# Graph convolution with residual layer norm: four chunks by k tiles at the front, one VectorE operation for layer 2's relu and residuals, and a last block that ends in two halves

### What is the reference?

```python
# x: 4096 x 256, adj: 4096 x 4096 (dense), W1, W2: 512 x 256, all float32
def _graph_conv(feats, adj, W, b):
    agg = adj @ feats
    cat = jnp.concatenate([feats, agg], axis=-1)
    return jax.nn.relu(jnp.einsum('nd,df->nf', cat, W) + b)
h = _graph_conv(x, adj, W1, b1)
g = jax.nn.relu(_graph_conv(h, adj, W2, b2) + h)
out = _layernorm(x + g, axis=-1)          # over the 256 features, eps 1e-5
```

### What does the change do?

- **Front.** `HEAD` goes from 2 to 4: chunks 2 and 3 of the first block are also loaded, split and multiplied by single k tiles. The three weight transfers go from chunks 4, 6, 8 to 6, 8, 10, the first features' from 5 to 8.
- **Residuals of layer 2.** relu(relu(a + b2) + h) + x equals max(a, -b2) + (b2 + h + x), because h is a relu and so never negative. VectorE makes b2 + h + x in SBUF after chunk 13 (`add_residuals`), and one operation per half reads `acc` in PSUM (`residual`), placed after chunk 1 of the next block. ScalarE's evacuation in layer 2 is gone; the next block's products wait for `resid_ready` instead of `act_ready`.
- **Last block.** It stands outside the loop. The products of its last two chunks are made for 256 rows at a time (`aggregate_piece`), and each 256 rows have their own residual, transposes, statistics, power and shift; the pieces' transposes alternate between `back` and `rows` (`tail_tile`). Statistics are combined with `bn_aggr`. Four tiles are normalised and stored each by itself, two stores issued by SyncE, two by ScalarE.

```diff
-    WEIGHTS_AT = {4: 0, 6: 1, 8: 2}
+    WEIGHTS_AT = {6: 0, 8: 1, 10: 2}
-    HEAD = 2
+    HEAD = 4
...
-                    if c == 5:
+                    if c == 8:
                         load_feats(0, 0, True)
...
+            def add_residuals(b):
+                dve.wait_ge(res_landed, 2 * 16 * (b + 1))
+                for half in range(HALVES):
+                    nc.vector.scalar_tensor_tensor(out=res_h[:, half, :], in0=res_h[:, half, :],
+                                                   scalar=bias2[:, half:half + 1],
+                                                   in1=res_x[:, half, :], op0=ALU.add,
+                                                   op1=ALU.add).then_inc(both_ready, 1)
+
+            def residual(half, at=slice(0, BLOCK)):
+                return nc.vector.scalar_tensor_tensor(out=act_t[:, half, at], in0=acc[:, half, at],
+                                                      scalar=minus_bias2[:, half:half + 1],
+                                                      in1=res_h[:, half, at], op0=ALU.max, op1=ALU.add)
+
             def residuals(b):
-                dve.wait_ge(res_landed, 2 * 16 * (b + 1))
-                for half in range(HALVES):
-                    dve.wait_ge(act_ready, HALVES * blocks_before(1, b) + half + 1)
-                    nc.vector.tensor_tensor(out=act_t[:, half, :], in0=act_t[:, half, :],
-                                            in1=res_h[:, half, :], op=ALU.add).then_inc(sum_ready, 1)
-                    dve.wait_ge(sum_ready, HALVES * b + half + 1)
-                    nc.vector.scalar_tensor_tensor(out=act_t[:, half, :], in0=act_t[:, half, :],
-                                                   scalar=0.0, in1=res_x[:, half, :], op0=ALU.max,
-                                                   op1=ALU.add).then_inc(resid_ready, 1)
+                dve.wait_ge(both_ready, HALVES * (b + 1))
+                for half in range(HALVES):
+                    if half == 0:
+                        dve.wait_ge(half_done, blocks_before(1, b) + 1)
+                    else:
+                        dve.wait_ge(chunk_used, chunks_before(1, b) + CHUNKS)
+                    residual(half).then_inc(resid_ready, 1)
+
+            def stats_piece(piece):
+                at = slice(piece * PAIR, (piece + 1) * PAIR)
+                dve.wait_ge(turned, 2 * LAST + piece + 1)
+                for j in range(piece * PAIR, (piece + 1) * PAIR):
+                    nc.vector.bn_stats(stats[:, j, :], tail_tile(j)).then_inc(stats_ready, 1)
+                dve.wait_ge(stats_ready, TILES * LAST + PAIR * (piece + 1))
+                for j in range(piece * PAIR, (piece + 1) * PAIR):
+                    nc.vector.bn_aggr(last_stats[:, j, :], stats[:, j, :]).then_inc(pair_ready, 1)
+                dve.wait_ge(pair_ready, 3 * LAST + PAIR * (piece + 1))
+                nc.vector.tensor_scalar(var_eps[:, at], last_stats[:, at, 1], EPS, None,
+                                        ALU.add).then_inc(eps_ready, 1)
...
# VectorE, the end
-            residuals(BLOCKS - 1)
-            normalize(BLOCKS - 1)
+            dve.wait_ge(both_ready, HALVES * BLOCKS)
+            residual_piece(0, 0)
+            residual_piece(0, 1)
+            residual_piece(1, 0)
+            stats_piece(0)
+            residual_piece(1, 1)
+            shift_piece(0)
+            stats_piece(1)
+            shift_piece(1)
+            normalize_tile(2)
...
# ScalarE, the end
-            evacuate(1, BLOCKS - 1)
-            normalize(BLOCKS - 1)
+            act.wait_ge(shift_ready, LAST + 1)
+            normalize_tile(0)
+            normalize_tile(1)
+            store_tile(1)
+            act.wait_ge(shift_ready, LAST + 2)
+            normalize_tile(3)
+            store_tile(3)
...
# TensorE
-                    pe.wait_ge(act_ready, HALVES * (blocks_before(layer, b) - 1) + half + 1)
+                    pe.wait_ge(resid_ready, HALVES * (b - 1) + half + 1)
...
+            def aggregate_piece(piece, half):
+                at = slice(piece * PIECE, (piece + 1) * PIECE)
+                g = slice(half * P, (half + 1) * P)
+                for c in range(PIECE_AT, CHUNKS):
+                    for j in range(CK):
+                        k = c * CK + j
+                        last = product(acc[:, half, at], (z_hi[:, k, g], z_lo[:, k, g]),
+                                       (chunk_hi[c % RING][:, j, at], chunk_lo[c % RING][:, j, at]),
+                                       False, k == KT - 1, resumed=piece == 1)
+                last.then_inc(piece_done, 1)
+
+            def finish():
+                for c in range(PIECE_AT, CHUNKS):
+                    pe.wait_ge(lo_ready, chunks_before(1, LAST) + c + 1)
+                aggregate_piece(0, 0)
+                aggregate_piece(0, 1)
+                pe.wait_ge(piece_ready, 1)
+                aggregate_piece(1, 0)
+                turn_piece(0)
+                aggregate_piece(1, 1)
+                turn_piece(1)
...
-            with pe.Fori(1, BLOCKS) as b:
+            with pe.Fori(1, LAST) as b:
                 block_products(1, b)
-            turn(BLOCKS - 1)
+            block_products(1, LAST, last_one=True)
+            finish()
```

More of the change, by code:

```diff
@@ L42, in graph_resnorm_kernel @@
     STORE_AT = 9
-    WEIGHTS_AT = {4: 0, 6: 1, 8: 2}
+    RESIDUAL_AT = 13
+    LAST = BLOCKS - 1
+    PIECE_AT = CHUNKS - 2
+    PIECE = BLOCK // 2
+    WEIGHTS_AT = {6: 0, 8: 1, 10: 2}
     CONST_AT = 12
-    HEAD = 2
+    HEAD = 4
     AGG_W, SELF_W, ROWS_W = range(3)
@@ L61, in graph_resnorm_kernel @@
         bias2 = sb("bias2", [P, HALVES])
+        minus_bias2 = sb("minus_bias2", [P, HALVES])
+        last_stats = sb("last_stats", [P, TILES, 2])
         identity = sb("identity", [P, P])
@@ L70, in graph_resnorm_kernel @@
         shift = sb("shift", [P, TILES])
-        sb("to_512", [P, 32])
+        sb("to_512", [P, 16])
         raw = [sb(f"raw{i}", [P, CK, BLOCK]) for i in range(RING)]
@@ L135, in graph_resnorm_kernel @@
         z_lo_ready = sem("z_lo_ready")
-        sum_ready = sem("sum_ready")
         resid_ready = sem("resid_ready")
+        both_ready = sem("both_ready")
+        minus_bias_ready = sem("minus_bias_ready")
+        piece_done = sem("piece_done")
+        piece_ready = sem("piece_ready")
+        tile_norm_ready = [sem(f"tile_norm_ready{j}") for j in range(TILES)]
         turned = sem("turned")
@@ L170, in load_x_tile, with tail_tile @@
             engine.dma_start(x_raw[c][:, j, :], x_rows[c, :, j, :]).then_inc(landed, 16)
+        def tail_tile(j):
+            return (back, rows)[j % 2][:, j, :]
         block = ctx.enter_context(nc.Block())
@@ L259, in _ @@
                 load_block(1, b)
-            store_rows(BLOCKS - 1)
+            for j in (0, PAIR):
+                sp.wait_ge(tile_norm_ready[j], 1)
+                sp.dma_start(out[LAST, j // PAIR, :, 0, :],
+                             norm[j // PAIR][:, 0, :]).then_inc(out_stored[j // PAIR], 16)
             for pair in range(2):
-                sp.wait_ge(out_stored[pair], 16 * BLOCKS)
+                sp.wait_ge(out_stored[pair], 16 * (LAST + PAIR))
         @block.scalar
@@ L326, in self_high, with evacuate @@
                 feat_high(feat_raw[:], self_split(layer, b))
-            def evacuate(layer, b):
-                bias = (bias1, bias2)[layer]
+            def evacuate(b):
                 for half in range(HALVES):
[L331 to L338, removed]
+                    act.wait_ge(lin_done, HALVES * b + half + 1)
+                    nc.scalar.activation(act_t[:, half, :], lin[:, half, :], ACT.Relu,
+                                         bias=bias1[:, half:half + 1]).then_inc(act_ready, 1)
             def h_high(b):
@@ L342, in h_high, with normalize_tile, store_tile @@
                 feat_high(act_t[:], h_split(b))
+            def normalize_tile(j):
+                pair = j // PAIR
+                nc.scalar.activation(norm[pair][:, j % PAIR, :], tail_tile(j), ACT.Identity,
+                                     bias=shift[:, j:j + 1],
+                                     scale=rstd[:, j:j + 1]).then_inc(tile_norm_ready[j], 1)
+            def store_tile(j):
+                act.wait_ge(tile_norm_ready[j], 1)
+                act.dma_start(out[LAST, j // PAIR, :, j % PAIR, :],
+                              norm[j // PAIR][:, j % PAIR, :]).then_inc(out_stored[j // PAIR], 16)
             def normalize(b):
@@ L372, in split_block @@
                     if of_h is not None and c == H_AT:
-                        evacuate(0, of_h)
+                        evacuate(of_h)
                         h_high(of_h)
@@ L376, in split_block @@
                         z_high(of_h)
-                    if layer == 1 and not first and c == EVAC_AT:
-                        evacuate(1, b - 1)
                     if layer == 1 and not first and c == NORM_AT:
@@ L389, in act_t_free @@
                     act.wait_ge(h_stored, 16 * b)
```

(86 more changed lines are left out.)

### What did one profiled run look like?

How to read it: one execution, slowest core, us unless ns; L and a number is a source line. 1 busy time by engine, 2 the same in 40 slices (tenths; PEclk the granted TensorE clock), 3 DMA queues, 4 the chain that set the end, 5 groups by cost and what they waited for, 6 DMA issues and landing times.

```text
span 808.9 us, 10362 instructions
## 1 busy us (share of the span) xinstructions
PE 797.0 (99%) x3623; PEld 662.1 (82%) x3623; DVE 417.5 (52%) x466; ACT 352.6 (44%) x376; POOL 8.4 (1%) x13
## 2 busy tenths in 40 slices
PE   8999999999999999999999999999999999999995
PEld 6888888888888888888888888888888888888884
DVE  6944444444444444553545456563555656355562
ACT  6744444344443444443445344444434444443441
POOL 0000000000000000000000000000000000000000
PEclk9999999999999999999999999999999999999998
DMA  9964655546546465464656566475666647666640
GB/s 342 391 208 167 211 178 172 193 156 212 177 156 213 150 212 178 156 226 161 209 168 211 202 235 237 159 254 209 233 229 235 236 162 250 211 233 231 233 132 26
DMA packets 48831, 164.91 MB, mean 204 GB/s; under 512 B 5680, under 2 KB 6320, under 8 KB 48816
## 3 DMA queue, kind: packets, MB, share of 16 engines
q1 hardware_dynamic: 48528, 164.45, 59.3%
q10 hardware_dynamic: 288, 0.26, 0.1%
HBM read 156.31 MB, written 8.39 MB: 204 GB/s over the span
## 4 chain that ended last, share of the span: by engine, by line
issue 99%; POOL 0%; POOLq 0%; ACT 0%; ACTq 0%; DVE 0%
POOL rstd L555 0%; POOLq L553 0%; ACT norm L348 0%; ACTq L50 0%; POOLq L555 0%; DVE shift L494 0%; POOL minus_half L551 0%; POOLq L733 0%
## 5 line engine op out<-in xcount | busy, mean ns | idle before, releaser
L412 DVE TENSOR_TENSOR chunk_lo<-raw,chunk_hi 128x1024 fp32r<-128x1024 f32 (+1 forms) x258 | 312.6, 1216 | 327.5 <-ACT chunk_hi L270 326.9
L270 ACT ACTIVATE chunk_hi<-raw 128x1024 fp32r<-128x1024 f32 x254 | 269.3, 1060 | 393.6 <-PE acc L564 386.3
L562 PE MATMUL acc<-chunk_hi,x_hi 128*128 128x512 f32 x510 | 198.7, 390 | 1.3 <-DVE x_lo L412 1.3
L562 PE MATMUL acc<-chunk_hi,z_hi 128*128 128x512 f32 x512 | 199.9, 390 | 0.0
L564 PE MATMUL acc<-chunk_hi,z_lo 128*128 128x512 f32 x512 | 199.4, 389 | 0.0
L563 PE MATMUL acc<-chunk_lo,z_hi 128*128 128x512 f32 x512 | 199.2, 389 | 0.0
L563 PE MATMUL acc<-chunk_lo,x_hi 128*128 128x512 f32 x510 | 198.5, 389 | 0.0
L564 PE MATMUL acc<-chunk_hi,x_lo 128*128 128x512 f32 x510 | 198.4, 389 | 0.0
L562 PEld LDWEIGHTS acc<-chunk_hi,x_hi 128*128 128x128 f32 x510 | 95.8, 188 | 21.7 <-DVE x_lo L412 1.5
L564 PEld LDWEIGHTS acc<-chunk_hi,z_lo 128*128 128x128 f32 x512 | 96.1, 188 | 20.1
L563 PEld LDWEIGHTS acc<-chunk_lo,z_hi 128*128 128x128 f32 x512 | 96.1, 188 | 19.7
(11 more groups left out here) (63 smaller groups left out, 373.4 us busy)
## 6 DMA issues: line engine op xcount, KB each, us to landing
raw<-adj_t SPq DMA_DIRECT2D x254, 512.0 KB, 3.4
feat_raw<-x_t SPq DMA_DIRECT2D x8, 512.0 KB, 4.3
h_t<-act_t SPq DMA_DIRECT2D x8, 512.0 KB, 3.8
feat_raw<-h_t SPq DMA_DIRECT2D x8, 512.0 KB, 6.2
res_h<-h_t SPq DMA_DIRECT2D x8, 512.0 KB, 5.3
res_x<-x_t SPq DMA_DIRECT2D x8, 512.0 KB, 6.3
out<-norm SPq DMA_DIRECT2D x16, 256.0 KB, 2.1
x_raw<-x_rows SPq DMA_DIRECT2D x14, 256.0 KB, 7.1
```

The costliest lines, as they stand in the source:

```text
L270: nc.scalar.activation(chunk_hi[c % RING][:], raw[c % RING][:], ACT.Copy).then_inc(hi_ready, 1)
L412: return nc.vector.tensor_tensor(out=out_lo, in0=src, in1=hi.bitcast(F32), op=ALU.subtract)
L562: nc.tensor.matmul(dst, sh, mh, start=start, stop=False)
```

### What were the times without the change?

| what | value |
|---|---|
| median of 3 runs | 810.27 us |
| the profiled execution: its own time, its span | 810.66 us, 808.9 us |
| TensorE (PE) busy, mean granted clock | 797.0 us (99%), 0.996 |
| VectorE (DVE), ScalarE (ACT), GpSimd (POOL) busy | 417.5, 352.6, 8.4 us |
| all waits of PE that the profile shows: on `act_t` (L466), on `warm` (L503), on `x_lo` (L412) | 1.6, 1.5, 1.3 us |
| `MATMUL acc<-chunk_hi,z_hi` 128x512 x512 | mean 390 ns (pipelined: a start every 0.23 us) |
| `act_t<-acc,bias` on ACT, 128x512 from PSUM, x16 | mean 690 ns |
| `x_lo<-x_raw,x_hi` on DVE, 128x256, in the first block | 0.42 us |
| all transfers of the first 24 us | 8.43 MB; 321 to 434 GB/s in each 0.6 us from 4.2 us on but for two (268 and 345) |

### Did it help?

The edit saved 0.55% of the run time.

The changed kernel takes 805.95 us (median of 5 runs, 805.75 to 806.31) against 810.27 (810.16 to 810.85): a ratio of 0.9945, 95% interval 0.9933 to 0.9956. The profiled execution took 805.75 us with a span of 803.9 (before: 810.66 and 808.9).

The account below looks back on a forecast made before the run. TensorE, busy 99% of the span, was the bound, so only front idle time and the tail behind its last product could be won: 810.3 - 1.1 (front) - 2.1 (tail) = 807.1 us, range 806.2 to 808.5.

Parts of the forecast that it names:

- all of the 1.1 us goes: Front: PE's 1.09 us idle before chunk 2 vanishes with single k tiles; low parts ready near 10.5, needed about 11.25.
- forecast 16.3 and 16.7: Front: chunk 4 should be ready near 16.3 us and needed near 16.7, with no weights ahead of it.
- no effect on PE: Layer 2's loop: VectorE's single operation takes about relu's 0.69 us per half; half 1 is needed 1.36 us after its last product.
- the wait that was feared: Loop: VectorE reaches residuals 1.2 us late, PE waits about 0.8 us for `acc` in seven blocks: 812.7 us; slower 0.04.
- 0.3 us more, and another 0.3: Tail: 48 products of 256 columns add 0.3 us, four transposes ahead of the last products 0.3; last product ends near 799.1.
- VectorE is also held up until the first piece's power is back, near 800.7: Tail: VectorE waits for the first piece's power, so the second half's statistics start at 800.75 us.
- the power (1.0): Tail: the power behind the last statistics and aggregations takes 1.0 us, starting from 802.2.
- with 2.7 us behind it: Tail: last store issued near 804.1 instead of 806.1, 2.7 us behind it, end at 806.8 instead of 808.9.
- statistics to power: Tail: statistics from 800.75 us, power from 802.2, with two of four statistics (half of 1.43 us) and two aggregations between.
- The last tile's work: Tail: after the power come the shift and one tile's 0.5 us, then the last store's issue near 804.1.
- The single operation's price: Layer 2: VectorE's single operation takes about as long as ScalarE's relu, 0.69 us per half; 0.4 for 256 columns at the tail.

### Why was the prediction wrong?

**The main cause of the outcome is the shorter chain behind TensorE's last product.** It went from 10.4 us (798.48 to 808.9) to 6.3 us (797.61 to 803.9), 4.1 us less, for 0.7 us more of products. The prediction had the mechanism right, a shorter wait at the front and a shorter chain at the end, and the sizes of several steps wrong; the largest miss is the wait that it saw for VectorE at the end (below). Timed one on top of the other, the parts are: relu and residuals as one VectorE operation, 1.69 us (810.40 to 808.71); the last block's end in two row halves and single tiles, 1.95 us (808.71 to 806.76); the front, 0.81 us (806.76 to 805.95). The two that act at the end make 3.6 us, where the prediction had 2.1; the front was put at 1.1.

**Front: "all of the 1.1 us goes". Right that the wait goes, too high by 0.2 to 0.3 us.** With chunk 2 by k tiles its first low parts were ready at 10.21 us, 0.8 us ahead of need, and PE ran on at 10.99 (forecast: ready near 10.5, needed near 11.25). But the 1.09 us was read from one execution that took 810.66 us, 0.3 to 0.4 us above the medians of that kernel (810.40 and 810.27). The front alone gave 0.86 us on the kernel before and 0.81 us on the changed one, by medians; the interval of the first, 0.4 to 1.9 us, includes the 1.1. The wait itself is not the measure either: in the changed kernel with its front put back, the first products ran slowly for longer, so PE waited only 0.29 us before chunk 2, and still it began that chunk 1.1 us later than with the front by k tiles (12.09 against 10.99). No later chunk was starved by the finer transfers, but it was close: chunk 4's low parts were ready at 16.36 us for products that started at 16.43 (forecast 16.3 and 16.7).

**Loop: "no effect on PE". Right for the wait that was feared.** PE shows no wait for `acc` in layer 2. A block's period fell from 47.17 to 47.13 us, some 0.2 us over layer 2, whose cause was not found.

**End, products: "0.3 us more, and another 0.3". Too low by 0.13 us.** From the first start to the last end, 48 products of 256 columns, 0.12 us apart, with four transposes among them took 6.34 us (791.27 to 797.61), and 24 whole products, in the kernel that kept them whole, 5.61 us (791.50 to 797.11): 0.73 us more, where 0.6 were forecast. The narrower products cost 0.3 as forecast; the transposes cost 0.43: with them in between, 0.67 us passed from one product (795.46) to the second one after it (796.13), instead of 0.24.

**End, "VectorE is also held up until the first piece's power is back, near 800.7": this is the step that failed most, 0.6 us.** It put the second half's statistics 1.65 us behind the last product; they began 1.06 us behind it (798.67 after 797.61). The first half's variance was done at 797.46, 0.15 us before the last product's end, where a power of 1.0 us that is back near 800.7 wants it some 0.5 us after that end; and its power took 0.70 us instead of 1.0, so it was back at 798.24, 0.63 us behind the last product and not 1.6. VectorE made the shift at 798.28 and then still stood idle for 0.23 us, released by the transposes into `rows`. So it was not the power that held up the statistics but the residual and the transposes, 0.48 us and some 0.5 us with the handing over. The prediction gives no working for the time of that variance, so which of its figures put it 0.65 us too late stays open.

**End, "the power (1.0)". Too high by 0.3 us, on the chain one for one.** The 1.01 us was the price for four columns; a half has two, and the operation took 0.70. With the last power widened to four columns again, it took 1.01 us, the chain behind the last product 6.64 instead of 6.34 us, and the kernel 806.25 us, 0.30 more.

**End, "with 2.7 us behind it". Too high by 0.3 us.** Behind the last store's issue were 2.4 us. The 2.8 us of before held two stores of 256 KB issued 0.4 us apart, the second in the first one's wake. With the output stored in the same two transfers of 256 KB, but the first pair two microseconds earlier, 2.5 us stood behind the last issue, and the kernel took 805.90 us, no more than with four single stores. That leaves the first pair's early start as what helps; no run holds the first pair back to show it. The Trainium skill, DMA: Bandwidth & Descriptors, section "Issuing engines are not separate DMA queues", says that starting transfers from several engines saves only the time that a sequencer needs to start them. The run agrees: four stores from two queues against two from one made no difference that could be measured.

The other steps of the end were right to 0.15 us: statistics to power 1.32 us (forecast 1.45). The last tile's work, from the power's return to the issue, took 0.8 us (forecast 0.9). Added up, the chain behind the last product was forecast at 7.7 us and measured at 6.3: 0.6 for the wait, 0.1 up to the power, 0.3 for the power, 0.1 for the last tile and 0.3 behind the issue make the 1.4. Against that stand 0.1 us more of products and 0.3 us less from the front, and for it the loop's 0.2: 1.2, where the kernel came out 1.15 us below the forecast.

**Hiding the first half's work pays less than it seems.** With the last two chunks' products whole and only the rest in halves the kernel took 806.66 us, 0.71 more. Its chain behind the last product grew by 1.5 us (6.3 to 7.8), but its products took 0.73 us less. So of the 1.95 us for the last block's end about one third comes from the overlap, and two thirds from what else changed behind the products. With the single operation alone that chain was 9.0 us (797.84 to 806.8), with whole products and the rest in halves 7.8. Of the 1.2 us between them 0.6 lie behind the last store's issue (2.8 and 2.2 us), 0.3 in the narrower power, 0.2 between the shift and that issue and 0.1 ahead of the power. Ahead of the power, a part that has nothing to do with halves is in it: `bn_aggr` in place of six small operations, 0.50 us instead of 0.80 from the last statistics to the variance. It was not timed alone.

**The single operation's price was read well enough.** It took 0.75 us for 512 columns and 0.48 for 256, PSUM and SBUF in, against 0.69 and 0.42 for VectorE's operations on the same sizes from SBUF alone: 0.06 us more at either size. The Trainium skill, VectorE: DVE Perf Modes, section "The TRN2 errata", lists a fixed part of 120 cycles from PSUM and 58 from SBUF at 0.96 GHz; the estimate from this, 0.065 us more whatever the size, agrees. Only the difference does: for the whole operation of 512 columns the same row gives an estimate of 0.66 us, and 0.75 was measured. What it saved was not its own length but two operations and two hand-overs: statistics began 1.32 us behind the last product instead of 2.76.

### What carries over to other kernels?

- When PE is busy for 99% of the span, write down the chain behind its last product engine by engine, with the duration of each operation at the size that it will have. Take no duration over from a wider tile: a power of four columns took 1.01 us and one of two 0.70, and the whole difference came out of the time.
- Before a split into halves is credited with hiding work, price what it adds on the bound engine: here 0.73 us of narrower products and early transposes took back half of the 1.5 us that overlap saved.
- A wait read from one execution's front carries that execution's chance: take the size from runs, or from several profiles, before it enters a sum.

### What did the runs show of the hardware that was not expected?

- **TensorE's first products can run at half pace while the granted clock reads 1.00.** In the changed kernel with its front put back (timeline, then the busy times of two stretches; the columns of the second are window, its length, PE, PEld, DVE, ACT and POOL busy with counts, granted clock, DMA share, GB/s):
```profile
5.74 1.06 PE L673 MATMUL acc<-chunk_lo,x_hi 128*128 128x512 f32 x2
6.59 1.06 PE L673 MATMUL acc<-chunk_hi,x_lo 128*128 128x512 f32 x2
7.45 0.48 PE L652 MATMUL acc<-chunk_hi,x_hi 128*128 128x512 f32 x1
...
12.09 0.50 PE L652 MATMUL acc<-chunk_hi,x_hi 128*128 128x512 f32 x1 [0.29 <-DVE x_lo L434]
```
```profile
4.70:7.45 2.75, 2.75 (x8) 2.13 (x8) 2.75 (x6) 2.11 (x5) 0.00 (x0) 1.00 1.01 357
7.45:12.00 4.55, 4.36 (x19) 3.28 (x17) 3.06 (x5) 3.09 (x5) 0.00 (x0) 1.00 1.03 411
```
  Two products start every 0.85 us until 7.45, 0.43 us for each, against 0.23 later. The Trainium skill, TensorE: Matmul & The Clock Gate, section "Back-to-back issue gap", gives N / 1.2 ns from one product to the next at the lower clock; the estimate for 512 columns, 427 ns, agrees with the 0.43. In the profile of before the same products were faster; these two lines hold two products each, and one takes 0.39 us:
```profile
5.51 0.73 PE L582 MATMUL acc<-chunk_lo,x_hi 128*128 128x512 f32 x2
6.08 0.62 PE L582 MATMUL acc<-chunk_hi,x_lo 128*128 128x512 f32 x2
```
  The first two start 0.34 us apart, the next two 0.23. So the profiles, one for each kernel, differ in when the fast pace sets in, with a granted clock of 1.00 throughout; why was not looked into. It moves the length of the front's wait (1.09 us in one profile, 0.29 in another) more than it moves the start of chunk 2 (12.34 and 12.09).
- **GpSimd's power costs 0.70 us for 128x2 and 1.01 us for 128x4**, the same in each profile to 0.01 us. An estimate from these two sizes is 0.155 us per column and some 0.4 us for the rest.
